# A path-product stage of a graph kernel: a quarter of its products on GpSimd, sums without closing products, attributes loaded after the first group

## Chip, cores and metric

The kernel runs on one core of a Trainium2 chip. The metric is the device time of one launch in microseconds (us).

## What is computed

Four graph layers follow each other. The change lies in the third, which adds, for each of 5,000 edges, 64 products of pieces of 32 numbers, and sums the result by destination node:

```python
def _L2_gnn_ref(x_nodes, x_edges, path_coeffs, src, dst, path_indices):
    x1 = x_nodes[src].reshape(-1, N_SEG, EXTENT)      # 16 pieces of 32
    x2 = x_edges.reshape(-1, N_SEG, EXTENT)
    i1, i2, i3 = (path_indices[:, 0], path_indices[:, 1], path_indices[:, 2])
    contrib = path_coeffs[None, :, None] * x1[:, i1, :] * x2[:, i2, :]
    edge_out = jnp.zeros((x2.shape[0], N_SEG, EXTENT), x_nodes.dtype).at[:, i3, :].add(contrib)
    out = jnp.zeros((n_nodes, OP_SIZE), x_nodes.dtype).at[dst].add(edge_out.reshape(-1, OP_SIZE))
    return out

h = jnp.maximum(_layernorm(x, axis=-1), 0.0)
x = x + _L2_gnn_ref(h, edge_attr_512, L2_gnn_path_coeffs, src, dst, L2_gnn_path_indices)
```

## The kernel before

The edges, sorted by destination, form 40 tiles of 128, handled as 10 groups of four tiles and 5 batches of eight. GpSimd gathers the 40 tiles of node rows with indirect DMAs; VectorE and ScalarE normalise them group by group. In a batch VectorE forms 64 products (one per path, 128 x 256 numbers, a piece of each of eight tiles, with the coefficient multiplied in) into a ring of eight buffers, and TensorE adds each to one of 16 segments of the eight PSUM banks by a product with the identity; in fp32 the profile shows each as two matmul records. Eight products with a row of zeros open the banks and eight more close them. ScalarE and VectorE then copy four banks each to SBUF, TensorE sums over edges of one destination in a tile, ScalarE copies the sums, and GpSimd adds them to the node table by indirect DMAs. The next batch's openings wait for those copies; the attributes are loaded by batches into two buffers.

Of the kernel before, what the change touches and what calls it, by code (L numbers as in the profile page):

```python
# [21 lines left out]
F32 = mybir.dt.float32  # L22
F32R = mybir.dt.float32r
BF16 = mybir.dt.bfloat16
I32 = mybir.dt.int32
# [777 lines left out]

def make_cut_sum(nc, ctx, q, ends, name, psum):
    c = Tables()
    c.q, c.dram, c.psum = q, ends, psum
    c.ends = ctx.enter_context(nc.sbuf_tensor(f"{name}_ends", [ET, D], F32))
    c.rows = c.ends
    c.kept = [nc.alloc_semaphore(f"{name}_kept{par}") for par in range(2)]
    c.got, c.added, c.ready, c.landed = (nc.alloc_semaphore(f"{name}_{s}") for s in ("got", "added", "ready", "landed"))  # L810
    return c
# [1132 lines left out]
BATCHES = ET // BT  # L1944
TERMS = 8


def path_products(nc, t, rows, paths, coeffs, raw):


    with ExitStack() as ctx:
# [11 lines left out]
        coef, ids = sb("coef", [P, PATHS]), sb("ids", [1, PATHS, 3], I32)  # L1963
        two_at, pair_at, sum_at = sb("two_at", [1, PATHS], I32), sb("pair_at", [1, PATHS], I32), sb("sum_at", [1, PATHS // 4], I32)
        nothing_row = sb("nothing_row", [1, D], BF16)
        total = ctx.enter_context(nc.psum_tensor("path_total", [P, SEG * BT * EXT], F32))
        norm = make_norm(nc, ctx, "pathn")
        cut = make_cut_sum(nc, ctx, 0, t.ends[0], "path_cut", total[:, 0:D])
        attr_loaded = [sem(f"attr_loaded{p}") for p in range(2)]
# [3 lines left out]
        relued, multiplied, accumulated = sem("relued"), sem("multiplied"), sem("accumulated")  # L1973
        closed, taken_a, taken_v, widened, summed, copied = (sem(s) for s in ("closed", "taken_a", "taken_v", "widened", "summed", "copied"))

# [8 lines left out]
        with nc.Block(no_gpsimd_drain=True) as block:  # L1984
            @block.sync
            def _(sp):
                sp.dma_start(ids[:].rearrange("o a b -> o (a b)"), paths.rearrange("(o a) b -> o (a b)", o=1)).then_inc(consts, 16)
                sp.dma_start(coef[:], coeffs.rearrange("(o d) -> o d", o=1).to_broadcast([P, PATHS])).then_inc(consts, 16)

                def load_attr(batch):  # L1990
                    if batch >= 2:
                        sp.wait_ge(multiplied, PATHS * (batch - 1))
                    sp.dma_start(attr[:, batch % 2], t.attr_sorted[batch * BT * P:(batch + 1) * BT * P, :].rearrange("(k p) d -> p k d", p=P)).then_inc(attr_loaded[batch % 2], 16)

                sp.wait_ge(gathered[1], GT * 16)
                load_attr(0)
                for g in range(2, EG):
                    sp.wait_ge(gathered[g], GT * 16)
                load_attr(1)
                for view, whole in raw:  # L2000
                    sp.dma_start(view[:], whole).then_inc(raw_loaded, 16)
                for batch in range(BATCHES):
                    for g in (2 * batch, 2 * batch + 1):
                        sp.wait_ge(copied, GT * (g + 1))
                        keep_ends(sp, cut, g, h[P - 1:P, g * GT:(g + 1) * GT, :])
                        if g % 2 == 0 and batch + 2 < BATCHES:
                            load_attr(batch + 2)
                load_kept_ends(sp, cut)
                sp.wait_ge(raw_loaded, 16 * len(raw))

            @block.gpsimd
            def _(pl):
# [4 lines left out]

                def scatter(batch):
                    for col in range(batch * BT, (batch + 1) * BT):
                        pl.wait_ge(copied, col + 1)  # L2020
                        nc.gpsimd.indirect_dma_start(out=rows, out_offset=bass.IndirectOffsetOnAxis(ap=t.node[0][:, col:col + 1], axis=0),
                                                     in_=h[:, col, :], in_offset=None, compute_op=ALU.add).then_inc(scattered, 16)
# [3 lines left out]
                for g in range(EG):  # L2026
                    pl.wait_ge(gathered[g], GT * 16)
                for batch in range(BATCHES):
                    scatter(batch)
                pl.wait_ge(scattered, 16 * ET)  # L2030
# [3 lines left out]
            def _(v):  # L2034
# [4 lines left out]
                v.wait_ge(pairs_listed, 1)  # L2039
                nc.vector.scalar_tensor_tensor(pair_at[:], ids[:, :, 0], float(EXT * D), two_at[:], ALU.mult, ALU.add).then_inc(pairs_listed, 1)  # L2040
                fours = ids[:, :, 2].rearrange("o (a b) -> o a b", b=4)
                nc.vector.tensor_copy(sum_at[:], fours[:, :, 3]).then_inc(sums_listed, 1)
                for digit in (2, 1, 0):
                    v.wait_ge(sums_listed, 3 - digit)
                    nc.vector.scalar_tensor_tensor(sum_at[:], sum_at[:], float(SEG), fours[:, :, digit], ALU.mult, ALU.add).then_inc(sums_listed, 1)
                v.wait_ge(pairs_listed, 2)

# [11 lines left out]
                def products(batch):  # L2059
# [3 lines left out]
                    for n in range(PATHS):  # L2063
# [3 lines left out]
                        if n % 4 == 0:  # L2067
                            _, at = nc.values_load_multi_w_load_instructions(pair_at[0:1, n:n + 4], engines=[mybir.EngineType.DVE],
                                                                             min_val=0, max_val=(D - EXT) * (D + 1), skip_runtime_bounds_check_because="path indices are below SEG")
                        one, two = (at[n % 4] >> 9).with_bounds(min_val=0, max_val=D - EXT), (at[n % 4] & (D - 1)).with_bounds(min_val=0, max_val=D - EXT)  # L2070
                        if done >= TERMS:
                            v.wait_ge(accumulated, done - TERMS + 1)
# [6 lines left out]
                for batch in range(BATCHES):  # L2079
# [3 lines left out]
                    if batch:  # L2083
                        v.wait_ge(summed, BT * batch)
                    for n in range(4, 8):
                        v.wait_ge(closed, 8 * batch + n + 1)
                        nc.vector.tensor_copy(o_bank(n), bank(n)).then_inc(taken_v, 1)
# [6 lines left out]
            def _(a):  # L2094
                norm_credit_scalar(a, norm)

                def apply(g):
# [8 lines left out]
                for batch in range(BATCHES):  # L2106
                    for g in (2 * batch, 2 * batch + 1):
                        if g >= 2:
                            a.wait_ge(summed, GT * (g - 1))
                        nc.scalar.copy(same[:, g % 2], t.same[0][:, g * GT:(g + 1) * GT, :]).then_inc(widened, 1)  # L2110
                    for n in range(4):
                        a.wait_ge(closed, 8 * batch + n + 1)
                        nc.scalar.copy(o_bank(n), bank(n)).then_inc(taken_a, 1)
# [13 lines left out]
            def _(pe):  # L2127
                pe.wait_ge(blank, 1)
                pe.wait_ge(sums_listed, 4)
                for batch in range(BATCHES):  # L2130
                    for n in range(8):
                        if batch:
                            pe.wait_ge(copied, BT * (batch - 1) + n + 1)
                        nc.tensor.matmul(bank(n), nothing_row[:, 0:P], nothing_row[:], start=True, stop=False)
                    for n in range(PATHS):
# [4 lines left out]
                        segment = (at[n % 16 // 4] >> (4 * (n % 4))) & (SEG - 1)  # L2140
                        pe.wait_ge(multiplied, done + 1)
                        nc.tensor.matmul(total[:, DS(segment * (BT * EXT), BT * EXT)], t.ident[:], term[:, done % TERMS, :], start=False, stop=False).then_inc(accumulated, 1)  # L2142
                    for n in range(8):
                        nc.tensor.matmul(bank(n), nothing_row[:, 0:P], nothing_row[:], start=False, stop=True).then_inc(closed, 1)
                    pe.wait_ge(taken_a, 4 * (batch + 1))
# [11 lines left out]

def sum_messages(nc, t, rows, raw, own_folded, table, out, cut_rows):


    name = "msg"
    with ExitStack() as ctx:
# [15 lines left out]
        norm = make_norm(nc, ctx, name + "n")  # L2178
        cut = make_cut_sum(nc, ctx, 0, t.ends[1], f"{name}_cut", row_ps[0])
        x_got = [sem(f"x_got{s}") for s in range(SLOTS)]  # L2180
# [22 lines left out]
        with nc.Block(no_gpsimd_drain=True) as block:  # L2203
# [71 lines left out]
            def _(a):  # L2275
# [46 lines left out]
                a.wait_ge(cut.added, 1)  # L2322
                nc.scalar.copy(cut_rows, cut.psum[0:ET, :]).then_inc(cut.ready, 1)

# [54 lines left out]

def last_layer(nc, t, rows, sides, raw, slope, out_rows, out, cut_rows):  # L2380


    name = "last"
    with ExitStack() as ctx:
# [22 lines left out]
        with nc.Block() as block:  # L2407
# [38 lines left out]
            def _(pl):  # L2446
                pl.sem_inc(finished, TILE_CREDIT)
                for k in range(GT):
                    if k == 2:
# [4 lines left out]
                nc.gpsimd.indirect_dma_start(out=sides, out_offset=bass.IndirectOffsetOnAxis(ap=t.cut_node[0][:, 0:1], axis=0),  # L2454
                                             in_=cut_rows, in_offset=None, compute_op=ALU.add).then_inc(summed, 16)
                pl.wait_ge(summed, 16 * (GT + 1))
# [145 lines left out]
def gnn_program(nc, x, src, dst, edge_attr, l0_eps, l0_w1, l0_b1, l0_g1, l0_be1, l0_w2, l0_b2, l0_g2, l0_be2,  # L2602
                l1_w1, l1_b1, l1_w2, l1_b2, coeffs, paths, wo_w, wo_b, wi_w, wi_b, ws_w, ws_b, mlp_w, mlp_b, slope, out):
    with ExitStack() as ctx:
# [24 lines left out]
        means = ctx.enter_context(nc.sbuf_tensor("means", [P, 2, GT, D], F32))  # L2629
        cut_rows = ctx.enter_context(nc.sbuf_tensor("cut_means", [ET, D], F32))  # L2630
        sum_messages(nc, t, t.x2, raw, t.folded[0], t.sides, means, cut_rows[:])
        last_layer(nc, t, t.x2, t.sides, raw[0], slope, out, means, cut_rows[:])

# [23 lines left out]
```

## Time and profile before

| What | Value |
|---|---|
| time, median of 3 runs | 2929.21 us (2924.87 to 2934.72) |
| the profiled execution: time, span | 2936.11 us, 2934.2 us |
| busy in the span: TensorE, VectorE, ScalarE, GpSimd | 85%, 64%, 39%, 34% |
| path stage, first gather to last table update | about 2033 to 2300 us |
| stretch 2115.35 to 2144.00 (products of batch 1): TensorE, VectorE, GpSimd busy | 28.65, 26.32, 6.75 us of 28.65 |
| stretch 2245.00 to 2273.84 (products of batch 4): TensorE, VectorE busy | 28.79, 23.70 us of 28.84 |
| GpSimd's scatter of a tile (line 2021), 40 of them | 1,577 ns mean, 0.3 us between two in a row |

Times within the execution count from the start of its span. An engine's busy time is the union of its instructions. Matmul records overlap, so the pace of TensorE is a stretch divided by its records, not their mean duration.

### The profile page before, as it was taken

Reading aid. Unit: us, or ns where it says so; the run is one execution under the profiler, and the core shown is the slowest. Engines: PE = TensorE matmul, PEld = TensorE weight load, DVE = VectorE, ACT = ScalarE, POOL = GpSimd, SP = SyncE. Lnnn points to the kernel's source line nnn. Section 1 sums busy time; section 2 is a strip of 40 time slices with the busy share of each in tenths; the row PEclk is TensorE's granted clock in tenths of the full one; section 3 lists DMA queues with packets and bytes.
Section 4 is the critical chain, followed back from the end, with each engine's and each line's share of the span. In section 5 each row is a group of like instructions: output and inputs, shape, how many; then the busy total and the mean of one; then the engine's idle time right before and its main releaser. Section 6 shows DMA issues by size and latency. Waiting matters only on the chain. (4 is left out here: it accounts for less than half of the span.)

```text
span 2934.2 us, 38245 instructions
## 1 busy us (share of the span) xinstructions
PE 2505.1 (85%) x11495; PEld 1971.2 (67%) x11495; DVE 1883.1 (64%) x4253; ACT 1152.9 (39%) x1921; POOL 989.1 (34%) x964
## 2 busy tenths in 40 slices
PE   6759999998999997444999749996799499996998
PEld 3327888887888886421877517885567288885887
DVE  7566666665644555344888406775787366656887
ACT  2264444444433433346555421111222244433554
POOL 0242111104754002224322243232422467652444
PEclk8789999999999998567999879998899699997999
DMA  3287666665889766987776498996734568867774
GB/s 123 88 289 246 219 221 220 217 230 185 333 323 402 291 237 228 412 310 280 256 237 211 142 342 263 304 324 211 216 71 79 139 149 182 163 108 222 239 247 158
DMA packets 268918, 669.01 MB, mean 228 GB/s; under 512 B 29204, under 2 KB 32475, under 8 KB 255574
## 3 DMA queue, kind: packets, MB, share of 16 engines
q1 hardware_dynamic: 162186, 366.12, 35.2%
q0 software_dynamic: 65792, 178.28, 24.3%
q10 hardware_dynamic: 40800, 122.89, 10.9%
q8 instruction: 70, 1.15, 0.2%
q14 instruction: 70, 0.57, 0.1%
HBM read 382.56 MB, written 284.39 MB: 227 GB/s over the span
## 5 line engine op out<-in xcount | busy, mean ns | idle before, releaser
L154 PE MATMUL gcn_rps<-gcn_wh,gcn_al 128*128 128x512 f32 x632 | 251.6, 398 | 10.6 <-DVE gcn_al L1842 10.5
L154 PE MATMUL up_yps<-up_ah,up_wl 128*128 128x512 f32 (+1 forms) x640 | 248.5, 388 | 1.4 <-DVE up_al L1149 1.4
L154 PE MATMUL down_ps<-down_zh,pool_low 128*128 128x512 f32 (+1 forms) x640 | 246.8, 386 | 2.2 <-DVE down_zl L1595 2.2
L155 PE MATMUL gcn_rps<-gcn_wl,gcn_ah 128*128 128x512 f32 x632 | 247.2, 391 | 0.0
L156 PE MATMUL gcn_rps<-gcn_wh,gcn_ah 128*128 128x512 f32 x632 | 247.0, 391 | 0.0
L156 PE MATMUL up_yps<-up_ah,up_wh 128*128 128x512 f32 (+1 forms) x640 | 246.6, 385 | 0.0
L155 PE MATMUL up_yps<-up_al,up_wh 128*128 128x512 f32 (+1 forms) x640 | 246.6, 385 | 0.0
L155 PE MATMUL down_ps<-down_zl,pool_high 128*128 128x512 f32 (+1 forms) x640 | 246.5, 385 | 0.0
L156 PE MATMUL down_ps<-down_zh,pool_high 128*128 128x512 f32 (+1 forms) x640 | 246.5, 385 | 0.0
L1892 ACT CAST gcn_ah<-gcn_tps 128x512 fp32r<-128x512 f32 x158 | 84.5, 596 | 280.8 <-PE gcn_tps L1925 280.3
L1588 DVE CAST down_zh<-pool_z 128x512 fp32r<-128x512 f32 (+1 forms) x160 | 69.6, 438 | 187.1 <-PE down_ps L156 178.0
L1811 POOL DMA_INDIRECT gcn_agg<-seg_a,gcn_index x158 | 150.7, 954 | 73.5 <-issue 35.9
L1154 DVE BATCH_NORM_STATS2 stats<-up_y 128x512 f32 (+2 forms) x160 | 103.1, 674 | 106.3 <-ACT up_y L1211 106.3
L2142 PE MATMUL path_total<-path_term,ident 128*128 128x256 f32 x640 | 146.5, 391 | 26.0 <-DVE path_term L2073 26.0
L2073 DVE SCALAR_TENSOR_TENSOR path_term<-path_h,path_coef,path_attr 128x256 f32 x320 | 134.9, 481 | 34.3 <-issue 14.9
L2220 POOL DMA_INDIRECT sides<-means,node x76 | 124.2, 1634 | 94.2 <-DVE means L2266 53.2
L2142 PEld LDWEIGHTS path_total<-path_term,ident 128*128 128x128 f32 x640 | 119.6, 194 | 53.5 <-issue 34.5
L2462 POOL TENSOR_TENSOR means<-last_x,last_side 128x512 f32<-128x512 f32 x79 | 101.8, 1289 | 159.3 <-DVE last_side L2519 159.3
L1211 ACT ACTIVATE up_y<-up_yps,up_bias 128x512 f32<-128x512 f32 (+1 forms) x160 | 102.3, 675 | 113.2 <-PE up_yps L156 111.1
L154 PEld LDWEIGHTS gcn_rps<-gcn_wh,gcn_al 128*128 128x128 f32 x632 | 119.5, 189 | 38.7 <-DVE gcn_al L1842 12.2
L1564 ACT ACTIVATE down_y<-down_ps,down_bias 128x512 f32<-128x512 f32 (+1 forms) x80 | 52.7, 679 | 234.1 <-PE down_ps L156 234.1
L1861 DVE SCALAR_TENSOR_TENSOR gcn_tmp<-gcn_rps,dis,gcn_bias 128x512 f32<-128x512 f32 x158 | 110.7, 745 | 47.4 <-PE gcn_rps L156 46.8
(412 smaller groups left out, 6346.8 us busy)
## 6 DMA issues: line engine op xcount, KB each, us to landing
y<-up_y ACTq DMA_DIRECT2D x38, 1024.0 KB, 4.1
pool_z<-y SPq DMA_DIRECT2D x19, 2048.0 KB, 11.7
sides<-down_const SPq DMA_DIRECT2D x20, 1024.0 KB, 12.9
seg_a<-gcnseg_out SPq DMA_DIRECT2D x20, 1024.0 KB, 6.8
up_x<-in_x SPq DMA_DIRECT2D x19, 1024.0 KB, 5.3
x<-up_x SPq DMA_DIRECT2D x19, 1024.0 KB
y<-down_y ACTq DMA_DIRECT2D x19, 1024.0 KB, 4.8
pool_z<-y SPq DMA_DIRECT2D x19, 1024.0 KB
```

What stands on the lines that cost most here:

```text
L154: nc.tensor.matmul(out, wl, ah, start=first, stop=False)
L155: nc.tensor.matmul(out, wh, al, start=False, stop=False)
L156: return nc.tensor.matmul(out, wh, ah, start=False, stop=last)
L1154: nc.vector.bn_stats(stats[:, m, DS(g, 1), :].rearrange("p o s -> p (o s)"), y[:, m, 0:(TAIL if tail else GR)]).then_inc(measured, 1)
L1211: nc.scalar.activation(y[:, m, 0:cols], y_ps[m % 4][:, 0:cols], ACT.Identity, bias=bias[:, 0, m:m + 1]).then_inc(biased, 1)
L1811: nc.gpsimd.indirect_dma_start(out=agg[:, par, k, :], out_offset=None, in_=t.seg_in, in_offset=bass.IndirectOffsetOnAxis(ap=index[:, par, ...
L1861: nc.vector.scalar_tensor_tensor(tmp[:, k, :], row_ps[k][:], t.dis[:, DS(g * GT + k, 1)], bias[:], ALU.mult, ALU.add).then_inc(scaled, 1)
L1892: nc.scalar.copy(ah[:, par, k], turn_ps[k][:]).then_inc(halved, 1)
L2073: nc.vector.scalar_tensor_tensor(term[:, done % TERMS, :].rearrange("p (t k) -> p t k", k=EXT), h[:, first_col:first_col + BT, DS(one, EXT ...
L2142: nc.tensor.matmul(total[:, DS(segment * (BT * EXT), BT * EXT)], t.ident[:], term[:, done % TERMS, :], start=False, stop=False).then_inc(a ...
L2220: nc.gpsimd.indirect_dma_start(out=table, out_offset=bass.IndirectOffsetOnAxis(ap=t.node[q][:, first + k:first + k + 1], axis=0), in_=out[ ...
L2462: nc.gpsimd.tensor_tensor(out[:, par, k, :], x[:, slot, k, :], side[:, slot, k, :], ALU.add).then_inc(finished, 1)
```

## The change

In batches 1 to 4 every fourth product is formed by GpSimd, without its coefficient, between GpSimd's scatters of the batch before; TensorE adds it with an identity that ScalarE has scaled by the coefficient. The ring has 16 buffers instead of 8. The openings carry the stop flag, each product is complete in itself, and the eight closing products are gone; the bank copies wait until all 64 products are added. The attributes of batch 0 are asked for after the first gathered group instead of the second. The buffer of the cut sums is one that exists already.

```diff
-TERMS = 8
+TERMS = 16
+SHARED = 4
...
+        scaled, shared_at = sb("scaled", [P, PATHS // SHARED, P]), sb("shared_at", [1, PATHS // SHARED], I32)
...
-        cut = make_cut_sum(nc, ctx, 0, t.ends[0], "path_cut", total[:, 0:D])
+        cut = make_cut_sum(nc, 0, t.ends[0], t.cut_sum, "path_cut", total[:, 0:D])
...
+        def shared(batch, n):
+
+            return batch > 0 and n % SHARED == SHARED - 1
+
+        def vector_done(batch, n=-1):
+
+            return sum(not shared(b, m) for b in range(batch + 1) for m in range(PATHS) if b < batch or m <= n)
...
                 def load_attr(batch):
                     if batch >= 2:
-                        sp.wait_ge(multiplied, PATHS * (batch - 1))
+                        sp.wait_ge(multiplied, vector_done(batch - 1))
+                    if batch >= 3:
+                        sp.wait_ge(shared_done, PATHS // SHARED * (batch - 2))
...
-                sp.wait_ge(gathered[1], GT * 16)
+                sp.wait_ge(gathered[0], GT * 16)
                 load_attr(0)
...
-                def scatter(batch):
-                    for col in range(batch * BT, (batch + 1) * BT):
+                def multiply(batch, j):
+                    n = SHARED * j + SHARED - 1
+                    done = PATHS * batch + n
+                    if j % 4 == 0:
+                        _, ats = nc.values_load_multi_w_load_instructions(shared_at[0:1, j:j + 4], engines=[mybir.EngineType.Pool],
...
+                    pl.wait_ge(accumulated, done - TERMS + 1)
+                    nc.gpsimd.tensor_tensor(term[:, done % TERMS, :].rearrange("p (t k) -> p t k", k=EXT), h[:, batch * BT:(batch + 1) * BT, DS(one, EXT)],
+                                            attr[:, batch % 2, :, DS(two, EXT)], ALU.mult).then_inc(shared_done, 1)
+
+                def scatter(cols):
+                    for col in cols:
...
-                for batch in range(BATCHES):
-                    scatter(batch)
+                pl.wait_ge(pairs_listed, 3)
+                loaded_at = [None] * 4
+                for batch in range(1, BATCHES):
+                    pl.wait_ge(relued, BT * (batch + 1))
+                    pl.wait_ge(attr_loaded[batch % 2], 16 * (batch // 2 + 1))
+                    for k in range(BT):
+                        multiply(batch, 2 * k)
+                        multiply(batch, 2 * k + 1)
+                        scatter([(batch - 1) * BT + k])
+                scatter(range((BATCHES - 1) * BT, ET))
...
+                        if shared(batch, n):
+                            continue
                         if done >= TERMS:
                             v.wait_ge(accumulated, done - TERMS + 1)
                         nc.vector.scalar_tensor_tensor(...
...
+                    v.wait_ge(accumulated, PATHS * (batch + 1))
                     for n in range(4, 8):
-                        v.wait_ge(closed, 8 * batch + n + 1)
                         nc.vector.tensor_copy(o_bank(n), bank(n)).then_inc(taken_v, 1)
...
+                a.wait_ge(consts, 32)
+                for j in range(PATHS // SHARED):
+                    n = SHARED * j + SHARED - 1
+                    nc.scalar.activation(scaled[:, j, :], t.ident[:], ACT.Identity, scale=coef[:, n:n + 1]).then_inc(scaled_made, 1)
...
+                    a.wait_ge(accumulated, PATHS * (batch + 1))
                     for n in range(4):
-                        a.wait_ge(closed, 8 * batch + n + 1)
                         nc.scalar.copy(o_bank(n), bank(n)).then_inc(taken_a, 1)
...
-                        nc.tensor.matmul(bank(n), nothing_row[:, 0:P], nothing_row[:], start=True, stop=False)
+                        nc.tensor.matmul(bank(n), nothing_row[:, 0:P], nothing_row[:], start=True, stop=True)
...
-                        pe.wait_ge(multiplied, done + 1)
-                        nc.tensor.matmul(total[:, DS(segment * (BT * EXT), BT * EXT)], t.ident[:], term[:, done % TERMS, :], start=False, stop=False).then_inc(accumulated, 1)
-                    for n in range(8):
-                        nc.tensor.matmul(bank(n), nothing_row[:, 0:P], nothing_row[:], start=False, stop=True).then_inc(closed, 1)
+                        if shared(batch, n):
+                            pe.wait_ge(shared_done, PATHS // SHARED * (batch - 1) + n // SHARED + 1)
+                        else:
+                            pe.wait_ge(multiplied, vector_done(batch, n))
+                        nc.tensor.matmul(total[:, DS(segment * (BT * EXT), BT * EXT)], scaled[:, n // SHARED, :] if shared(batch, n) else t.ident[:], term[:, done % TERMS, :], start=False, stop=True, skip_group_check=True).then_inc(accumulated, 1)
```

## Rows read from the trace of the kernel before

**Rows 1.** Timeline, end of batch 1: start us, us, engine, line, what, count, [idle before].
```profile
2115.35 9.98 PE L2142 MATMUL path_total<-path_term,ident 128*128 128x256 f32 x45
...
2143.59 1.90 PE L2144 MATMUL path_total<-path_nothing_row 1*128 1x512 bf16 x8
...
2145.22 2.45 DVE L2087 COPY path_o<-path_total 128x512 f32<-128x512 f32 x4
...
2147.77 9.47 PE L2150 MATMUL path_total<-path_o,path_same 128*128 128x512 f32 x16 [2.29 <-issue]
```
**Rows 2.** Timeline, start of the path stage: VectorE and the loads.
```profile
2040.94 2.47 DVE L756 BATCH_NORM_STATS2 pathn_stats<-path_h 128x6 f32<-128x512 f32 x4 [3.44 <-DMA path_h<-x,other]
...
2045.87 0.38 SPq L1993 DMA_DIRECT2D path_attr<-attr_sorted  x1
...
2061.04 1.67 DVE L2073 SCALAR_TENSOR_TENSOR path_term<-path_h,path_coef,path_attr 128x256 f32 x4 [10.63 <-issue]
```
**Rows 3.** Page, groups of instructions: busy us, mean ns, idle before; GpSimd's product-like operation.
```profile
L2462 POOL TENSOR_TENSOR means<-last_x,last_side 128x512 f32<-128x512 f32 x79 | 101.8, 1289 | 159.3 <-DVE last_side L2519 159.3
```

More of the change, by code:

```diff
@@ L801, in add_cut_rows, with make_cut_sum @@
                                  in_=t.cut_sum[:], in_offset=None, compute_op=ALU.add).then_inc(landed, 16)
-def make_cut_sum(nc, ctx, q, ends, name, psum):
+def make_cut_sum(nc, q, ends, rows, name, psum):
     c = Tables()
     c.q, c.dram, c.psum = q, ends, psum
-    c.ends = ctx.enter_context(nc.sbuf_tensor(f"{name}_ends", [ET, D], F32))
-    c.rows = c.ends
+    c.ends = c.rows = rows
     c.kept = [nc.alloc_semaphore(f"{name}_kept{par}") for par in range(2)]
@@ L1964, in path_products @@
         two_at, pair_at, sum_at = sb("two_at", [1, PATHS], I32), sb("pair_at", [1, PATHS], I32), sb("sum_at", [1, PATHS // 4], I32)
+        scaled, shared_at = sb("scaled", [P, PATHS // SHARED, P]), sb("shared_at", [1, PATHS // SHARED], I32)
+        shared_done, scaled_made = sem("shared_done"), sem("scaled_made")
         nothing_row = sb("nothing_row", [1, D], BF16)
@@ L1973, in path_products @@
         relued, multiplied, accumulated = sem("relued"), sem("multiplied"), sem("accumulated")
-        closed, taken_a, taken_v, widened, summed, copied = (sem(s) for s in ("closed", "taken_a", "taken_v", "widened", "summed", "copied"))
+        taken_a, taken_v, widened, summed, copied = (sem(s) for s in ("taken_a", "taken_v", "widened", "summed", "copied"))
+        def shared(batch, n):
+            return batch > 0 and n % SHARED == SHARED - 1
+        def vector_done(batch, n=-1):
+            return sum(not shared(b, m) for b in range(batch + 1) for m in range(PATHS) if b < batch or m <= n)
         def bank(n):
@@ L2016, in gather_rows @@
                                                      in_offset=bass.IndirectOffsetOnAxis(ap=t.other[0][:, col:col + 1], axis=0)).then_inc(gathered[col // GT], 16)
-                def scatter(batch):
-                    for col in range(batch * BT, (batch + 1) * BT):
+                def multiply(batch, j):
[3 more added lines that the diff above has]
+                        _, ats = nc.values_load_multi_w_load_instructions(shared_at[0:1, j:j + 4], engines=[mybir.EngineType.Pool],
+                                                                         min_val=0, max_val=(D - EXT) * (D + 1), skip_runtime_bounds_check_because="path indices are below SEG")
+                        loaded_at[0:4] = ats
+                    at = loaded_at[j % 4]
+                    one, two = (at >> 9).with_bounds(min_val=0, max_val=D - EXT), (at & (D - 1)).with_bounds(min_val=0, max_val=D - EXT)
+                    pl.wait_ge(accumulated, done - TERMS + 1)
[3 more added lines that the diff above has]
+                    for col in cols:
                         pl.wait_ge(copied, col + 1)
@@ L2040, in _ @@
                 nc.vector.scalar_tensor_tensor(pair_at[:], ids[:, :, 0], float(EXT * D), two_at[:], ALU.mult, ALU.add).then_inc(pairs_listed, 1)
+                v.wait_ge(pairs_listed, 2)
+                nc.vector.tensor_copy(shared_at[:], pair_at[:].rearrange("o (a b) -> o a b", b=SHARED)[:, :, SHARED - 1]).then_inc(pairs_listed, 1)
                 fours = ids[:, :, 2].rearrange("o (a b) -> o a b", b=4)
@@ L2045, in _ @@
                     nc.vector.scalar_tensor_tensor(sum_at[:], sum_at[:], float(SEG), fours[:, :, digit], ALU.mult, ALU.add).then_inc(sums_listed, 1)
-                v.wait_ge(pairs_listed, 2)
                 def statistics(g):
@@ L2129, in _ @@
                 pe.wait_ge(sums_listed, 4)
+                pe.wait_ge(scaled_made, PATHS // SHARED)
                 for batch in range(BATCHES):
@@ L2155, with sum_messages @@
 BEHIND = 4
-def sum_messages(nc, t, rows, raw, own_folded, table, out, cut_rows):
+def sum_messages(nc, t, rows, raw, own_folded, table, out):
     name = "msg"
@@ L2178, in sum_messages @@
         norm = make_norm(nc, ctx, name + "n")
-        cut = make_cut_sum(nc, ctx, 0, t.ends[1], f"{name}_cut", row_ps[0])
+        cut = make_cut_sum(nc, 0, t.ends[1], t.cut_sum, f"{name}_cut", row_ps[0])
         x_got = [sem(f"x_got{s}") for s in range(SLOTS)]
@@ L2322, in _ @@
                 a.wait_ge(cut.added, 1)
-                nc.scalar.copy(cut_rows, cut.psum[0:ET, :]).then_inc(cut.ready, 1)
+                nc.scalar.copy(t.cut_sum[:], cut.psum[0:ET, :]).then_inc(cut.ready, 1)
             @block.tensor
@@ L2377, in _, with last_layer @@
                 sp.wait_ge(own_got, 16)
-def last_layer(nc, t, rows, sides, raw, slope, out_rows, out, cut_rows):
+def last_layer(nc, t, rows, sides, raw, slope, out_rows, out):
     name = "last"
@@ L2454, in _ @@
                 nc.gpsimd.indirect_dma_start(out=sides, out_offset=bass.IndirectOffsetOnAxis(ap=t.cut_node[0][:, 0:1], axis=0),
-                                             in_=cut_rows, in_offset=None, compute_op=ALU.add).then_inc(summed, 16)
+                                             in_=t.cut_sum[:], in_offset=None, compute_op=ALU.add).then_inc(summed, 16)
                 pl.wait_ge(summed, 16 * (GT + 1))
@@ L2629, in gnn_program @@
         means = ctx.enter_context(nc.sbuf_tensor("means", [P, 2, GT, D], F32))
-        cut_rows = ctx.enter_context(nc.sbuf_tensor("cut_means", [ET, D], F32))
-        sum_messages(nc, t, t.x2, raw, t.folded[0], t.sides, means, cut_rows[:])
-        last_layer(nc, t, t.x2, t.sides, raw[0], slope, out, means, cut_rows[:])
+        sum_messages(nc, t, t.x2, raw, t.folded[0], t.sides, means)
+        last_layer(nc, t, t.x2, t.sides, raw[0], slope, out, means)
 NAMES = ["x", "src", "dst", "edge_attr_512", "L0_gnn_eps", "L0_gnn_W1", "L0_gnn_b1", "L0_gnn_g1", "L0_gnn_be1", "L0_gnn_W2",
```

## The prediction

> In the path stage the order is rigid: TensorE adds 64 products, eight banks are copied out, TensorE sums them, and the next batch begins. In batch 1 TensorE is busy from 2115.35 to the closing at 2143.59, 28.2 us, while 45 passes took 9.98 us; at that pace 128 take about 27.9 us once the overlapping end of the last pass is taken off [rows 1]. So TensorE, not VectorE, sets the pace, and moving a quarter of VectorE's products saves little directly: 0.3 to 0.8 us in each of four batches, about 3 us.
>
> The tail saves more than it seems. From the first closing product to the first sum lie 4.2 us, because VectorE's copies, 2.45 us, begin only after the statistics [rows 1]. With fewer products and sixteen buffers VectorE finishes its statistics before TensorE ends; copying then starts at once, and about 3.0 us remain. That saves 1.0 to 1.2 us in each of batches 1 to 4, about 4.5 us. Batch 0 shares nothing and stays tied to VectorE.
>
> The attributes of batch 0 are asked for at 2045.87, when the second group has landed, and the first product runs at 2061.04 after 10.6 us idle. Group 0 was there by 2040.94, so the load starts 4.9 us sooner [rows 2]. I count 4.5 us of that, and 1 us for fewer waits on buffers. The sum is 13 us.
>
> GpSimd must keep up. Half of 1,289 ns is 0.65 us a product [rows 3]; two products and a scatter (1.58 us plus 0.3) come to 3.3 us, an estimate, against 3.5 us of TensorE for eight products.
>
> The strongest way to slower: GpSimd's products on strided pieces take 2 us, a pair with its scatter 5.9 us, the last twelve 35 us, 7 us beyond TensorE's work in each of four batches: about 2944 us after the savings.
>
> I predict 2916 us, range 2906 to 2931; faster by over 0.3% 0.66, within 0.3% 0.23, slower by over 0.3% 0.11.

## The result and the profile after

The changed kernel took 2923.18 us (median of 20 runs, 2920.03 to 2930.07), the kernel before 2931.51 us (20 runs). The two medians are 8.3 us apart; the ratio over all runs is 0.998, 95% interval 0.9972 to 0.9988, which is 5.9 us less (3.5 to 8.2), where 13 us were forecast.

The path stage is taken here from its first gather to the first gather of the next stage: 270.5 us before, 266.7 us after, by the two profiles. Up to the sums of batch 0 (the start of TensorE's sums over edges) it is 71.4 us before and 67.2 us after; from there to the sums of batch 4 it is 172.9 and 173.1 us. So the profiles put the whole gain of the stage in batch 0. Batches 1 to 4, where GpSimd now forms a quarter of the products, are not shorter. Two profiles are two single executions: their spans, 2934.2 and 2921.7 us, differ by 12.5 us, of which 3.8 lie in this stage, 6.9 ahead of it and 1.8 behind it. Ahead of the stage both kernels do the same, so a difference of spans is not the worth of the change.

The timeline of the changed kernel at the start of the stage (first gather at 2026.60), which answers to [rows 2]:

```profile
2033.95 0.38 SPq L2005 DMA_DIRECT2D path_attr<-attr_sorted  x1
2033.96 2.47 DVE L756 BATCH_NORM_STATS2 pathn_stats<-path_h 128x6 f32<-128x512 f32 x4 [3.08 <-DMA path_h<-x,other]
...
2042.57 2.47 DVE L756 BATCH_NORM_STATS2 pathn_stats<-path_h 128x6 f32<-128x512 f32 x4 [4.09 <-DMA path_h<-x,other]
...
2051.06 1.67 DVE L2109 SCALAR_TENSOR_TENSOR path_term<-path_h,path_coef,path_attr 128x256 f32 x4 [3.96 <-ACT path_h L2140]
```

The load starts with the first group, and the first product runs 24.5 us after the first gather instead of 27.6. It no longer waits for the attributes but for ScalarE's normalisation of the second group, whose rows now land 8.6 us after the first group's instead of 4.9.

The end of batch 1, against [rows 1]:

```profile
2131.53 2.46 DVE L756 BATCH_NORM_STATS2 pathn_stats<-path_h 128x6 f32<-128x512 f32 x4
...
2133.21 2.05 ACT L2153 COPY path_o<-path_total 128x512 f32<-128x512 f32 x4 [23.29 <-PE path_total L2186]
...
2134.43 2.45 DVE L2123 COPY path_o<-path_total 128x512 f32<-128x512 f32 x4
...
2136.98 8.80 PE L2192 MATMUL path_total<-path_o,path_same 128*128 128x512 f32 x16 [3.81 <-issue]
```

VectorE's statistics still end after TensorE's products, and its copies start 1.2 us after ScalarE's, as before. (In batches 3 and 4 VectorE has no statistics to take, and there the copies start together.) The reason is in VectorE's products. The instructions of their line, with durations in ns as least/median/most, before:

```profile
L2073 DVE SCALAR_TENSOR_TENSOR path_term<-path_h,path_coef,path_attr x320: 476/480/552, 2061.0 to 2272.3; 128x256 f32 x160
```

and after, with GpSimd's (which answer to [rows 3]):

```profile
L2109 DVE SCALAR_TENSOR_TENSOR path_term<-path_h,path_coef,path_attr x256: 470/478/1989, 2051.1 to 2261.2; 128x256 f32 x128
```
```profile
L2040 POOL TENSOR_TENSOR path_term<-path_h,path_attr x64: 717/1008/1566, 2089.4 to 2257.6; 128x256 f32 x64
```

The shortest GpSimd product, 717 ns, is close to the 0.65 us forecast. But some VectorE products now last up to 1,989 ns: 57 of the 256 take more than 560 ns, where before the longest took 552. Each of the 57 overlaps a product of GpSimd, and 46 of them end 0.28 or 0.29 us after one. GpSimd's timeline in batch 1 after, and the VectorE products that ran in three short windows of it (2108.9 to 2109.1, 2110.0 to 2110.2, 2111.2 to 2111.4), show when:

```profile
2108.46 0.72 POOL L2040 TENSOR_TENSOR path_term<-path_h,path_attr 128x256 f32 x1 [1.00 <-PE path_total L2186]
2109.34 1.58 POOL L2046 DMA_INDIRECT x<-path_h,node  x1 [0.16 <-issue]
2110.37 1.30 POOL L2040 TENSOR_TENSOR path_term<-path_h,path_attr 128x256 f32 x1
```
```profile
L2109 DVE SCALAR_TENSOR_TENSOR path_term<-path_h,path_coef,path_attr x1: 1001/1001/1001, 2108.5 to 2108.5; 128x256 f32 x1
```
```profile
L2109 DVE SCALAR_TENSOR_TENSOR path_term<-path_h,path_coef,path_attr x2: 475/475/475, 2109.8 to 2110.2; 128x256 f32 x2
```
```profile
L2109 DVE SCALAR_TENSOR_TENSOR path_term<-path_h,path_coef,path_attr x1: 1387/1387/1387, 2110.6 to 2110.6; 128x256 f32 x1
```

While GpSimd multiplies, VectorE's product takes 1,001 or 1,387 ns; under the scatter alone it takes 475. The 1.30 us of GpSimd's second product here do not show the reverse: its record begins before the scatter ahead of it has ended, at 2110.92, and ends 0.75 us after that. But GpSimd is held up too. In batch 2 its product took 1.00 us instead of 0.72 where a VectorE product had just begun (GpSimd's timeline, then the one VectorE product that ran in the window 2149.95 to 2150.2):

```profile
2149.90 1.00 POOL L2040 TENSOR_TENSOR path_term<-path_h,path_attr 128x256 f32 x1 [6.14 <-PE path_total L2186]
```
```profile
L2109 DVE SCALAR_TENSOR_TENSOR path_term<-path_h,path_coef,path_attr x1: 478/478/478, 2149.8 to 2149.8; 128x256 f32 x1
```

In one uninterrupted stretch of batch 1, 39 VectorE products take 25.27 us, 0.65 us each, so four paths (three on VectorE, one on GpSimd) cost VectorE 1.94 us. Before, 32 products of batch 2 took 14.15 us, 0.44 us each and 1.77 us for four. So one product moved to GpSimd saves VectorE 0.44 us and holds it up by 0.62 (1.94 less three times 0.44):

```profile
2106.34 25.27 DVE L2109 SCALAR_TENSOR_TENSOR path_term<-path_h,path_coef,path_attr 128x256 f32 x39 [0.16 <-issue]
```
```profile
2171.32 14.15 DVE L2073 SCALAR_TENSOR_TENSOR path_term<-path_h,path_coef,path_attr 128x256 f32 x32 [0.43 <-PE path_total L2142]
```

### The profile page after: what moved, and what is told of

Read it like the earlier page. It is cut to its first block and busy times, and to the rows that moved or that the text cites. A ratio compares the mean times of both kernels' runs of the same rounds, so it can differ in the third digit from the quotient of the medians.

```text
span 2921.7 us, 38203 instructions
## 1 busy us (share of the span) xinstructions
PE 2491.1 (85%) x11455; PEld 1963.5 (67%) x11455; DVE 1895.1 (65%) x4190; ACT 1158.6 (40%) x1937; POOL 1042.9 (36%) x1028
## 5 line engine op out<-in xcount | busy, mean ns | idle before, releaser
L1587 DVE CAST down_zh<-pool_z 128x512 fp32r<-128x512 f32 (+1 forms) x160 | 69.3, 436 | 187.5 <-PE down_ps L156 178.0
L2109 DVE SCALAR_TENSOR_TENSOR path_term<-path_h,path_coef,path_attr 128x256 f32 x256 | 143.5, 629 | 19.6 <-PE path_total L2186 10.6
L2186 PE MATMUL path_total<-path_term,ident 128*128 128x256 f32 x512 | 128.7, 393 | 20.6 <-DVE path_term L2109 20.4
L154 PEld LDWEIGHTS down_ps<-down_zh,pool_low 128*128 128x128 f32 x640 | 120.7, 189 | 26.3 <-issue 2.5
```

What stands on the lines that cost most here:

```text
L154: nc.tensor.matmul(out, wl, ah, start=first, stop=False)
L2109: nc.vector.scalar_tensor_tensor(term[:, done % TERMS, :].rearrange("p (t k) -> p t k", k=EXT), h[:, first_col:first_col + BT, DS(one, EXT ...
```

## The experiments

**All products on VectorE.** Ring, missing closings and sooner attributes stay.

```diff
-            return batch > 0 and n % SHARED == SHARED - 1
+            return False
...
-                    for k in range(BT):
-                        multiply(batch, 2 * k)
-                        multiply(batch, 2 * k + 1)
-                        scatter([(batch - 1) * BT + k])
+                    scatter(range((batch - 1) * BT, batch * BT))
```

> The changed kernel, but VectorE forms all 64 products of every batch again; the ring of 16, the missing closings and the sooner attributes stay. The path stage (its first gather to the next stage's first gather) is 270.5 us in the profile of before and 266.7 us in that of the changed kernel. Theory (GpSimd's products and VectorE's exclude each other, so three products on VectorE and one on GpSimd cost VectorE as much as four of its own): the stage stays at 265 to 267 us, every VectorE product near 0.48 us, and the time is that of the changed kernel within 2 us. Rival (sharing helps TensorE's pace as forecast, and something else ate the gain): the stage grows by about 3 us or more, to 270 us.

Measured: 2922.54 us, ratio to before 0.9976 (0.9963 to 0.9990); stage 261.1 us. The time is that of the changed kernel, so the sharing brings nothing that can be measured. The stage is 5.6 us shorter than in the changed kernel, more than the theory allowed. The table below shows that 2.3 us of it lie in products and copies, which are thus longer with the sharing than without it, and 3.3 us in the sums, whose clock differs between executions.

**GpSimd only writes.** Three fills with zeros stand in for each of its products, so a quarter of the products of batches 1 to 4 is left out.

```diff
...
-                    nc.gpsimd.tensor_tensor(term[:, done % TERMS, :].rearrange("p (t k) -> p t k", k=EXT), ...
+                    for turn in range(2):
+                        nc.gpsimd.memset(term[:, done % TERMS, :], 0.0).then_inc(filled, 1)
+                        pl.wait_ge(filled, 2 * (PATHS // SHARED * (batch - 1) + j) + turn + 1)
+                    nc.gpsimd.memset(term[:, done % TERMS, :], 0.0).then_inc(shared_done, 1)
```

> The changed kernel, but GpSimd's product is replaced by three fills of the same buffer with zeros, one after the other, so GpSimd is occupied as often but reads nothing from SBUF; a quarter of the products of batches 1 to 4 is left out. Theory (VectorE is held up while GpSimd reads its two operands): VectorE's products go back to about 0.48 us each, VectorE ends its statistics before TensorE ends its products, the distance from ScalarE's first bank copy to the first sum falls from 3.8 to about 2.7 us in batches 1 and 2, and the stage falls from 266.7 to about 260 us (time about 6 us below the changed kernel). Rival (VectorE is held up by GpSimd's instructions as such, by the scatters between them or by the ring's waits): VectorE's products stay at 0.6 to 0.7 us in the mean and the stage at 266 to 268 us.

Measured: 2919.22 us, ratio 0.9959 (0.9946 to 0.9973); stage 258.1 us. By the medians that is 4.0 us below the changed kernel, where about 6 were expected, and the two intervals of the ratio just touch. The fills occupy GpSimd 0.94 us for each product left out, more than a product alone, and VectorE's products are back at 0.48 us. Instructions of the two lines, then the end of batch 1 (VectorE's timeline and the full one):

```profile
L2111 DVE SCALAR_TENSOR_TENSOR path_term<-path_h,path_coef,path_attr x256: 471/479/517, 2053.3 to 2250.1; 128x256 f32 x128
```
```profile
L2041 POOL MEMSET path_term<- x128: 312/312/919, 2090.8 to 2252.6; 128x256 f32 x128
L2043 POOL MEMSET path_term<- x64: 312/312/315, 2091.6 to 2253.0; 128x256 f32 x64
```
```profile
2128.65 2.46 DVE L756 BATCH_NORM_STATS2 pathn_stats<-path_h 128x6 f32<-128x512 f32 x4
2131.26 0.38 DVE L760 BATCH_NORM_AGGREGATE pathn_mv<-pathn_stats 128x2 f32<-128x6 f32 x4
2134.38 2.48 DVE L2125 COPY path_o<-path_total 128x512 f32<-128x512 f32 x4 [2.74 <-PE path_total L2188]
```
```profile
2134.30 2.05 ACT L2155 COPY path_o<-path_total 128x512 f32<-128x512 f32 x4 [22.39 <-PE path_total L2188]
...
2136.96 8.60 PE L2194 MATMUL path_total<-path_o,path_same 128*128 128x512 f32 x16 [2.70 <-ACT path_o L2155]
```

VectorE has ended its statistics and waits 2.74 us for TensorE; both engines copy at once, and the sums follow 2.66 us after ScalarE's first copy instead of 3.77. The rival, that GpSimd's instructions as such, its scatters or the ring hold VectorE's products up, falls: all three are still there.

**The sooner attributes alone**, on the kernel before.

```diff
-                sp.wait_ge(gathered[1], GT * 16)
+                sp.wait_ge(gathered[0], GT * 16)
                 load_attr(0)
```

> The kernel before with one line changed: the attributes of batch 0 are asked for after the first gathered group. Theory (this line brings all of the measured gain): the stage falls from 270.5 to about 266.3 us, the first product runs 24 to 25 us after the first gather instead of 27.6, and the time falls by about 4 us. Rival (the ring of 16 and the missing closings bring the gain): the stage falls by 1.5 us at most, because the second group lands later by what the attributes take.

Measured: 2930.94 us, ratio 0.9999 (0.9989 to 1.0009); stage 266.8 us. The stage behaves as expected, the first product runs 24.4 us after the first gather, but the time, expected about 4 us lower, doesn't show it: at most 3.2 us of gain lie in the interval.

**Later attributes in the changed kernel**: the same line put back there.

```diff
-                sp.wait_ge(gathered[0], GT * 16)
+                sp.wait_ge(gathered[1], GT * 16)
                 load_attr(0)
```

> The changed kernel with one line put back: the attributes of batch 0 are asked for after the second gathered group. Theory (the sooner attributes shorten the path stage by 3.7 us, and what the larger ring and the missing closings save in batches 1 to 4 is taken back by GpSimd's products): the stage returns from 266.7 to about 270.4 us and the time to within 3 us of the kernel before. Rival (the sooner attributes bring nothing that lasts, as the unchanged time with that line alone suggests): the stage stays at 266 to 268 us and the time at that of the changed kernel, about 6 us below before.

Measured: 2931.62 us, ratio 1.0002 (0.9990 to 1.0014); stage 267.8 us. In time the gain is gone, as the theory has it. The stage, expected at 270.4 us, lies in the rival's range. In the profile batch 0 is 3.6 us longer than in the changed kernel, but this execution's sums ran at a higher clock and hid it; it was also the fastest of the twelve, 2923.29 us.

**Ring and missing closings alone**: all products on VectorE, and the attributes after the second group.

```diff
-            return batch > 0 and n % SHARED == SHARED - 1
+            return False
...
-                sp.wait_ge(gathered[0], GT * 16)
+                sp.wait_ge(gathered[1], GT * 16)
...
```

> The kernel in which VectorE forms all products again, with the attributes asked for after the second group: what is left of the change is the ring of 16 buffers and the sums without closing products. Theory (these two save about 1.4 us in each of batches 1 to 4): the stage falls from 270.5 to about 265 us, the time by about 5 us. Rival (the 261 us of the run with all products on VectorE came from sums that happened to run at a higher clock): the stage stays at 268 us or more, and the time falls by 2 us at most.

Measured: 2927.96 us, ratio 0.9992 (0.9982 to 1.0001); stage 267.0 us. Neither side is met: 3.5 us of stage, and 2.3 us of time, with an interval that just reaches no change. The 261 us seen with the sooner attributes came partly from the clock, as the rival had it. This pair of runs differs in the attributes' line alone: with the later load 0.9992 of before, with the sooner 0.9976, an estimate of 4.7 us for the line, with an uncertainty as large as itself.

**The kernel before, profiled again.** No edit.

> The kernel before once more, for a second profile: it shows how much the path stage differs between two executions of one kernel. Theory (stage lengths of single profiles can be compared to about 1 us): 269.5 to 271.5 us. Rival (differences of 4 us between profiles are chance): a stage that differs from 270.5 us by 3 us or more.

Measured: a single execution of 2933.39 us, stage 272.8 us, 2.2 us more than in the first profile; 1.7 us of it up to the sums of batch 0. That is between the two sides. Differences of 2 us in one profile's batch 0 can be chance.

All eight profiles, in us. "Products and copies" runs from TensorE's first product of a batch to its sums, summed over batches 1 to 4; "sums" from the start of a batch's sums to TensorE's first product of the next batch, four times. The rest, 26 to 27 us, is the end of the stage.

| Kernel | stage | first gather to sums of batch 0 | products and copies | sums |
|---|---|---|---|---|
| before | 270.5 | 71.4 | 129.0 | 44.0 |
| before, again | 272.8 | 73.1 | 128.9 | 44.2 |
| sooner attributes alone | 266.8 | 68.2 | 128.9 | 43.8 |
| ring and no closings | 267.0 | 69.3 | 126.4 | 43.9 |
| changed, attributes late | 267.8 | 70.8 | 129.4 | 40.2 |
| changed | 266.7 | 67.2 | 128.6 | 44.5 |
| all on VectorE | 261.1 | 67.7 | 126.3 | 41.3 |
| GpSimd only writes | 258.1 | 67.2 | 122.3 | 41.5 |

Products and copies agree within 1 us between kernels with the same code there: 128.9 to 129.0 as before, 126.3 and 126.4 with the ring and no sharing, 128.6 and 129.4 with the sharing. So the sharing itself made them 2.2 to 3.1 us longer. The sums don't agree. The busy time of their instructions in the four stretches (stretch, its length, TensorE, weight loads, granted clock, DMA), changed kernel and the one with late attributes:

```profile
2136.98:2147.54 10.56, 8.80 (x16) 3.50 (x16) 0.84 0.46 79
...
2224.37:2236.30 11.93, 10.17 (x16) 4.05 (x16) 0.74 0.35 45
```
```profile
2143.30:2152.16 8.86, 7.10 (x16) 2.92 (x16) 1.00 0.48 94
...
2227.79:2236.72 8.93, 7.11 (x16) 2.93 (x16) 1.00 0.41 50
```

## Why the forecast of 13 us became 6

The forecast had three parts: a quarter of the products off VectorE would let TensorE run at its own pace (3 us), VectorE would then end its statistics before TensorE's products so that the bank copies start at once (4.5 us), and earlier attributes and fewer buffer waits would shorten batch 0 (5.5 us). It put 2916 us, and the time was 2923.18 us.

- **That VectorE, with fewer products, would be free earlier: wrong.** This is the step that failed. It treated VectorE's and GpSimd's products as independent and asked only whether GpSimd keeps up. VectorE's product reads two operands from SBUF (the memory on the chip that both engines work on), as GpSimd's does, and the two hold each other up: VectorE's 478 ns became 1,001 and 1,387 ns during a GpSimd product and stayed at 475 ns under a scatter. Four paths cost VectorE 1.94 us with the sharing and 1.77 us without, so giving work away made it slower; TensorE's pace, 27.9 us for 64, is 1.74 us for four. With the rest of the change kept and every product back on VectorE, products and copies were 2.3 us shorter in the profile (126.3 against 128.6 us), and the time was the same, 2922.54 us. With GpSimd's product replaced by three fills that read nothing, 0.94 us of GpSimd's time together (and a quarter of the products so left out), no VectorE product took over 517 ns, and the kernel took 2919.22 us, 0.9959 of the time before (0.9946 to 0.9973) instead of 0.998. This hold-up, a term that the forecast did not have, is the main cause of the small outcome.
- **The two terms that hung on it, 7.5 us: right in size, lost in the changed kernel.** From TensorE's first product of a batch to its sums over edges, batches 1 to 4 together took 129.0 us before, 128.6 us in the changed kernel and 122.3 us with the fills. So 6.7 us were there to be had, and 6.3 of them were taken back. With the fills, 64 products take 27.9 us on TensorE to the copies' start and the copies 2.66 us, in every batch; the forecast had 27.9 and 3.0. Its reason for the copies applies to batches 1 and 2 alone, as in batches 3 and 4 VectorE takes no statistics at all. In those two the sums began 2.65 us after ScalarE's first copy in the changed kernel too, instead of 3.52; in batches 1 and 2 it stayed at 3.77 and 3.85 (3.77 and 3.61 before). The products took most of that gain back: to the start of the copies they needed 28.8, 29.5, 29.3 and 28.0 us in batches 1 to 4, against 28.7, 28.3, 28.6 and 29.0 before.
- **That GpSimd would keep up: right.** Its shortest product took 717 ns where 650 were estimated, and the changed kernel's trace has no wait of TensorE for GpSimd. Two products and a scatter come to 3.2 us by the forecast's own terms, not the 3.3 that it wrote, and took 3.45 us (from the product that begins at 2113.83 to its counterpart at 2117.28). The strongest way to slower, a GpSimd product of 2 us, didn't come: the longest record, which begins under a scatter, lasted 1,566 ns.
- **Batch 0: right in direction, somewhat smaller.** From the first gather to the sums of batch 0 the profile shows 4.2 us less than before, where 5.5 were forecast; a second profile of the kernel before was 1.7 us longer there, so the size is uncertain by that. The first product came 3.1 us sooner, not 4.5, since the earlier load slows the gather: the second group landed 8.6 us after the first instead of 4.9.

What brought the 5.9 us is then, by the profiles, mostly batch 0. With the attributes late again the changed kernel took 2931.62 us, 1.0002 of before (0.9990 to 1.0014): the gain is gone. The same line alone on the kernel before shortened its stage by 3.7 us in the profile, yet the time stayed at 0.9999 (0.9989 to 1.0009). With the ring and every product on VectorE it brought the time from 0.9992 to 0.9976 of before, 4.7 us, with intervals that overlap. These don't quite fit one number; an estimate for the line is 2 to 4 us, from the 3.7 us of the profile and the 3.2 us that the interval still allows, and whether it made more of the 5.9 in the changed kernel stays open. Ring and missing closings without any sharing shortened products and copies by 2.6 us in the profile, and the time was 0.9992 (0.9982 to 1.0001).

The Trainium skill, "SBUF — State Buffer", section "Who interferes with whom", says that a VectorE instruction with two SBUF inputs contends with a GpSimd instruction that reads SBUF, not with one that only writes it. The traces agree on both sides: up to 1,989 ns beside GpSimd's products, at most 517 ns beside its fills.

## What to carry to other kernels

Before moving elementwise work from VectorE to GpSimd, ask what both read at the same time: here a VectorE product with two operands in SBUF and a GpSimd product that reads SBUF took turns. Compare the price of a share on VectorE (here 0.44 us) with the hold-up that it causes (here 0.62 us, so that four paths took 1.94 us instead of 1.77) and not with GpSimd's idle time. And split a stage into stretches that repeat to 1 us before comparing two profiles, since others in it move by more through the clock alone.

## What the runs showed of the hardware

- GpSimd's product and VectorE's product with two SBUF operands held each other up, in either order: VectorE's 478 ns became 1,001 behind a GpSimd product, and GpSimd's 0.72 us became 1.00 behind a VectorE product that had just begun. Fills of 128 x 256 by GpSimd (312 ns) and its scatters left VectorE's products alone, at most 517 ns. Not so every instruction of VectorE: its TENSOR_SCALAR of 128 x 4 with one operand, 170 ns as a rule, took 622 ns under a scatter of the kernel with fills in place of GpSimd's products.
- The granted clock of the stretch with the same 16 passes of sums lay between 0.74 and 1.00 from batch to batch, with the same code; at 0.74, 0.84 and 1.00 the passes took 10.17, 8.80 and 7.10 us. Over four batches it made 40.2 to 44.5 us of one stage, not far from what the whole change brought. 1.00 is 2.4 GHz throughout; the lower means are stretches run partly at 1.2 GHz, in the changed kernel after TensorE had stood idle for 2.7 to 4.3 us during the copies. But the stretches at 1.00, with the attributes late, followed idling of 3.8 and 2.7 us, and what decides between them was not found.
- A load of 2 MB beside the gathers delayed the gathered rows: the second group of four tiles landed 8.6 us after the first instead of 4.9 when the load was started before it.
